# Stage boundaries reordered in a graph network kernel: dense blocks one turn ahead, two chunks finished inside the last layer

### Which function is being tuned?

```python
def attention(x, e, src, dst):
    hn = (x @ W_node).reshape(n, H, D);  he = (e @ W_edge).reshape(-1, H, DE)
    logits = leaky_relu(w_k[src] + w_q[dst] + w_e, 0.01)
    ex = exp(logits - segment_max(logits, dst)[dst])
    attn = ex / segment_sum(ex, dst)[dst]
    return segment_sum(hn[src] * attn, dst) + bias + x

def gcn_conv(h, W, b):                     # edges and one self loop for each node
    xw = h @ W;  norm = dis[row] * ew * dis[col]
    return segment_sum(xw[row] * norm, col) + b

x = layernorm(x + attention(x, edge_attr, src, dst))
h = gcn_conv(x, W0, b0)
for W, b in ((W1, b1), (W2, b2)):
    h = gcn_conv(relu(h), W, b)
out = layernorm(x + relu(h))
```

### What does the change do?

Each layer does the 14 blocks of turn 0 before its first chunk, and turn j then does the blocks of turn j + 1, so that the last turn has none. The carry chain is cut in two: its input is copied straight after the last scan, and its way out and back lie around the last chunk's matmuls. In layer 3, chunks 0 and 1 are loaded again and finished behind chunks 24 and 25. In the attention stage the scan's factors `AB` and the reciprocals `RD` move from SBUF to PSUM, and the transposes of a chunk go through two PSUM banks in halves of four and three, each copied by itself.

```diff
+EARLY = (24, 25)
-        AB, B = sb("AB", [P, SW, C1]), sb("B", [P, SW, C1])
+        B = sb("B", [P, SW, C1])
+        UL1 = sb("UL1", [P, C, D])
-        RD = sb("RD", [P, H, C])
-        TRP = [flat[:, 0:W], flat[:, 1024:1024 + W]]
+        TRP = ps[:, 0, :], ps[:, 1, :]
+        AB = flat[:, 1024:1024 + SW * C1].rearrange("p (f t) -> p f t", t=C1)
+        RD = ps[:, 7, 448:448 + H * C].rearrange("p (h t) -> p h t", t=C)
...
# SyncE: loads and stores
-                def four(j):
+                def four(j, blocks=True):
                     for b in range(R4):
-                        for s in BEFORE[b]:
-                            block(j, s)
+                        if blocks:
+                            for s in BEFORE[b]:
+                                block(j + 1, s)
...
-                turns(sp, NB4 - 1, four)
-                four(NB4 - 1)
+                for s in range(TURN):
+                    block(0, s)
+                turns(sp, NB4 - 2, four)
+                four(NB4 - 2)
                 for m in range(BLOCKS - LAG, BLOCKS):
                     block_stores(m, m)
+                if l == 2:
+                    for k in range(2):
+                        need(l_out[1][k], 2 * HALF + 16)
+                        final_load(k, k)
+                four(NB4 - 1, blocks=False)
...
# TensorE (ScalarE and VectorE have the same order of turns)
-                def gcn_four(j):
+                def gcn_four(j, blocks=True):
                     for b in range(R4):
-                        for s in BEFORE[b]:
-                            dense(j, s)
-                        gcn(j * R4 + b, b % 2, j * 2 + b // 2)
+                        k = j * R4 + b
+                        if blocks:
+                            for s in BEFORE[b]:
+                                dense(j + 1, s)
+                        if isinstance(k, int) and k == CH - 1:
+                            chain_out(2 + l, SL)
+                        gcn(k, b % 2, j * 2 + b // 2)
...
-                turns(pe, NB4 - 1, gcn_four)
-                gcn_four(NB4 - 1)
+                for s in range(TURN):
+                    dense(0, s)
+                turns(pe, NB4 - 2, gcn_four)
+                gcn_four(NB4 - 2)
                 for s in range(drain):
                     dense(TURNS, s)
-                chain(2 + l, SL)
+                gcn_four(NB4 - 1, blocks=False)
+                chain_home(2 + l, SL)
...
# ScalarE, attention: the copies of the transposes
-                fn(TS[(1, 2, 0)[i]][:, b % 2].rearrange("p q m -> p (q m)"), TRP[(3 * b + i) % 2], ACT.Copy).then_inc(S["g_ev"], 1)
+                for h, (q0, q1) in enumerate(((0, 4), (4, 7))):
+                    act.wait_ge(S[("g_trd", "g_tre", "g_trx")[i]], k * 2 + h + 1)
+                    fn(TS[(1, 2, 0)[i]][:, b % 2, q0:q1, :].rearrange("p q m -> p (q m)"), TRP[h][:, 0:(q1 - q0) * P], ACT.Copy).then_inc(S["g_ev"], 1)
...
# VectorE
+                    if isinstance(k, int) and k == CH - 1:
+                        v.tensor_copy(LS[:, 0:D], SS[:, 1, 0:D, C]).then_inc(S["chain_in"], 1)
...
+                        if isinstance(k, int) and k == CH - 1:
+                            carry_sums(2 + l, SL)
                         rows_of(k, b, j)
+                        if l == 2 and isinstance(k, int) and k in EARLY:
+                            finish(EARLY.index(k), EARLY.index(k), 0)
+
+                for s in range(TURN):
+                    dense(l, 0, s)
+                sums(0, 0, 0)
+                turns(dve, NB4 - 2, gcn_four, step, each)
+                gcn_four(NB4 - 2)
                 for s in range(drain):
                     dense(l, TURNS, s)
-                v.tensor_copy(LS[:, 0:D], SS[:, 1, 0:D, C]).then_inc(S["chain_in"], 1)
+                gcn_four(NB4 - 1, blocks=False)
...
             def finish_four(j):
                 for b in range(R4):
                     k = j * R4 + b
-                    finish(k, b, j)
+                    if not isinstance(k, int) or k >= len(EARLY):
+                        finish(k, b, j)
```

More of the change, by code:

```diff
@@ L214, in build @@
         XO = rows_sb[:, 0:TURN * WIDE].rearrange("p (s t f) -> p s t f", s=TURN, f=D)
-        UL = (UU[:, 1], AB[:, :, :].rearrange("p f t -> p (f t)")[:, 0:W].rearrange("p (t f) -> p t f", f=D))
+        UL = (UU[:, 1], UL1[:, :, :])
         DH = sb("DH", [P, 2, WIDE])
@@ L250, in build @@
         ew_p = flat[:, 3072 + D * C1:3072 + D * C1 + C]
-        est_p = ps[:, 6, 0:4 * C].rearrange("p (i t) -> p i t", t=C)
-        b2_p = ps[:, 6, 64:64 + D]
+        V = flat[:, 2048:2048 + W].rearrange("p (t f) -> p t f", f=D)
+        est_p = flat[:, 2048 + W:2048 + W + 4 * C].rearrange("p (i t) -> p i t", t=C)
+        b2_p = flat[:, 2048 + W + 4 * C:2048 + W + 4 * C + D]
         names = """consts_set zeroed loaded_dst loaded_idx loaded_w filled ends_loaded seam_set weights_ready
@@ L412, in gat_load @@
                 if not (isinstance(k, int) and k < 1):
-                    need(S["g_tre"], k)
+                    need(S["g_tre"], k * 2)
                 sp.dma_start(XD4[:, b], slots(xd_dram, k)).then_inc(g_in[b % 2], 16)
@@ L447, in _, with final_load @@
             store_normed(CH - 1, 1)
+            def final_load(k, b):
+                if not (isinstance(k, int) and k < 2):
+                    need(S["f_o"], k - 1)
+                sp.dma_start(UL[b], slots(u_dram, k)).then_inc(g_in[b], 16)
+                sp.dma_start(EA[:, b], slots(x1_dram, k)).then_inc(g_in[b], 16)
             for l in range(3):
@@ L546, in _ @@
                 need(l_out[1][b], 3 * HALF)
[L548 to L552, removed]
             def final_four(j):
                 for b in range(R4):
-                    final_load(j * R4 + b, b % 2)
+                    k = j * R4 + b
+                    if not isinstance(k, int) or k >= 2:
+                        final_load(k, b % 2)
             turns(sp, NB4, final_four)
@@ L749, in _, with chain_out @@
             last.then_inc(S["rows_T"], 1)
-            def chain(n, SM, with_max=False):
+            def chain_out(n, SM, with_max=False):
                 pe.wait_ge(S["chain_in"], n + 1)
@@ L756, in chain, with chain_home @@
                 last.then_inc(S["chain_T"], 1)
+            def chain_home(n, SM, with_max=False):
                 pe.wait_ge(S["chain_back_in"], n + 1)
@@ L761, in chain @@
                 last.then_inc(S["chain_back"], 1)
-            chain(0, SM)
+            chain_out(0, SM)
+            chain_home(0, SM)
             pe.wait_ge(S["loaded_w"], WLOADS * 16)
@@ L829, in transposed @@
                 n = k * 3 + i
-                if not (isinstance(n, int) and n < 2):
-                    pe.wait_ge(S["g_ev"], n - 1)
-                pairs_T(TRP[(3 * b + i) % 2], rows_sb, S[signal])
+                for h, (q0, q1) in enumerate(((0, 4), (4, 7))):
+                    since(S["g_ev"], n * 2 + h - 1)
+                    for q in range(q0, q1):
+                        last = tr(TRP[h][:, (q - q0) * P:(q - q0 + 1) * P], rows_sb[:, 2 * q:2 * q + 2, :].rearrange("p t f -> p (t f)"),
+                                  ident[:, :])
+                    last.then_inc(S[signal], 1)
             def products(k, b):
                 b2 = b % 2
-                pe.wait_ge(S["g_ev"], k * 3 + 3)
+                pe.wait_ge(S["g_ev"], k * 6 + 6)
                 if not (isinstance(k, int) and k == 0):
@@ L862, in _ @@
             gat_four(NB4 - 1)
-            chain(1, SM, with_max=True)
+            chain_out(1, SM, with_max=True)
+            chain_home(1, SM, with_max=True)
             for l in range(3):
@@ L1016, in sources @@
                 if not (isinstance(k, int) and k < 1):
-                    act.wait_ge(S["g_trx"], k)
+                    act.wait_ge(S["g_trx"], k * 2)
                 fn(XC, G[:, b, :, 0:D], ACT.Copy).then_inc(S["g_xc"], 1)
             def evac(k, b, i):
-                act.wait_ge(S[("g_trd", "g_tre", "g_trx")[i]], k + 1)
                 if not (isinstance(k, int) and k < 2):
                     act.wait_ge(S["g_lg"], k - 1)
-                fn(TS[(1, 2, 0)[i]][:, b % 2].rearrange("p q m -> p (q m)"), TRP[(3 * b + i) % 2], ACT.Copy).then_inc(S["g_ev"], 1)
+                for h, (q0, q1) in enumerate(((0, 4), (4, 7))):
+                    act.wait_ge(S[("g_trd", "g_tre", "g_trx")[i]], k * 2 + h + 1)
+                    fn(TS[(1, 2, 0)[i]][:, b % 2, q0:q1, :].rearrange("p q m -> p (q m)"), TRP[h][:, 0:(q1 - q0) * P], ACT.Copy).then_inc(S["g_ev"], 1)
             def deviation(k):
@@ L1071, in _ @@
                 gat(k, k % R4, k // R4, last=(k == CH - 1))
-            deviation(CH - 1)
             def seam_exp(n, *tiles):
@@ L1087, in _ @@
             seam_exp(2, wS[:, :], wC[:, :])
+            deviation(CH - 1)
             seam_norm(1)
@@ L1124, in last_layer, with finish @@
                     square(m - 2, DH[:, s % 2], XO[:, (s - 2) % TURN].rearrange("p t f -> p (t f)"), "c_sq", "c_u")
```

(80 more changed lines are left out.)

### Where does the old version spend its time?

One profiled execution on the slowest core, in us unless ns is written; L12 is line 12 of the kernel. 1 busy time (PEld: TensorE's weight loads), 2 busy tenths in 40 slices (PEclk: granted clock), 3 DMA queues, 4 the chain that ended last, 5 costly groups with the idle time before them and its releaser, 6 DMA issues.

```text
span 3301.7 us, 43000 instructions
## 1 busy us (share of the span) xinstructions
PE 1623.5 (49%) x10241; PEld 1391.1 (42%) x10241; DVE 1950.0 (59%) x3695; ACT 1170.5 (35%) x2657; POOL 2416.3 (73%) x2458
## 2 busy tenths in 40 slices
PE   3666664454545366666637566655666663000000
PEld 2665554444445255555535455544555552000000
DVE  6877785788877544444434544435777776634330
ACT  2666664444444233333313233323445442100000
POOL 6777777777777377777667777747777773777777
PEclk9999997656666577777767777767888886555555
DMA  5777774444444356666546666655777774212210
GB/s 144 223 219 210 215 219 114 140 143 140 148 137 124 107 188 202 196 202 202 171 138 214 192 200 198 204 172 177 252 236 253 247 254 146 96 65 76 66 64 19
DMA packets 291949, 554.04 MB, mean 168 GB/s; under 512 B 65759, under 2 KB 74205, under 8 KB 291838
## 3 DMA queue, kind: packets, MB, share of 16 engines
q1 hardware_dynamic: 216254, 478.05, 41.8%
q0 software_dynamic: 75584, 74.78, 11.4%
HBM read 309.38 MB, written 245.87 MB: 168 GB/s over the span
## 4 chain that ended last, share of the span: by engine, by line
POOL 42%; issue 15%; DMA 7%; DVE 3%; PE 1%; POOLq 1%; ACT 0%; SPq 0%; DVEq 0%; ACTq 0%
POOL GX L619 30%; POOL out_rows L663 11%; DMA GX<-tab_dram,ix 6%; DVE B L1556 0%; POOL G L619 0%; POOLq L663 0%; POOL ix L581 0%; DVE SS L1558 0%; DMA pre_dram<-PR 0%; DMA tab_dram<-yrow,seam_i 0%; PE ps L880 0%; PE ps L875 0%; DMA prow<-pre_dram,seam_i 0%; PE ps L929 0%; DVE SS L1442 0%
## 5 line engine op out<-in xcount | busy, mean ns | idle before, releaser
L619 POOL DMA_INDIRECT GX<-tab_dram,ix x1176 | 1186.1, 1009 | 354.1 <-issue 340.0
L619 POOL DMA_INDIRECT G<-in_x,ix x392 | 433.8, 1107 | 117.9 <-issue 116.8
L663 POOL DMA_INDIRECT out_rows<-G,ix x392 | 385.5, 983 | 167.3 <-issue 117.0
L619 POOL DMA_INDIRECT GX<-in_x,ix x392 | 380.1, 970 | 118.1 <-issue 115.3
L1554 DVE COPY B<-SS 128x64 f32<-128x64 f32 x84 | 20.6, 245 | 509.7 <-DMA GX<-tab_dram,ix 509.7
L741 PE MATMUL ps<-ident,G 128*128 128x128 f32 x1564 | 265.7, 297 | 46.6 <-DMA G<-tab_dram 26.7
L1104 ACT ACTIVATE rows_sb<-DH 128x512 f32<-128x512 f32 x196 | 122.1, 623 | 420.9 <-DVE DH L1525 420.9
L913 PE MATMUL ps<-W1b,TS 128*128 128x128 f32 (+1 forms) x782 | 134.5, 328 | 192.6 <-DVE DH L1525 192.6
L913 PE MATMUL ps<-W0b,TS 128*128 128x128 f32 (+1 forms) x782 | 132.3, 324 | 187.8 <-DVE DH L1525 187.8
L741 PEld LDWEIGHTS ps<-ident,G 128*128 128x128 f32 x1564 | 201.9, 155 | 53.5 <-issue 49.2
L741 PE MATMUL ps<-ident,PR 128*128 128x128 f32 x392 | 89.2, 397 | 268.8 <-ACT PR L1018 268.5
(11 more groups left out here) (292 smaller groups left out, 4617.8 us busy)
## 6 DMA issues: line engine op xcount, KB each, us to landing
tab_dram<-rows_sb SPq DMA_DIRECT2D x291, 256.0 KB
G<-tab_dram SPq DMA_DIRECT2D x291, 256.0 KB
tab_dram<-Y SPq DMA_DIRECT2D x84, 448.0 KB, 2.6
IN<-tab_dram SPq DMA_DIRECT2D x84, 448.0 KB
pre_dram<-PR SPq DMA_DIRECT2D x84, 448.0 KB
IN<-srcT_dram SPq DMA_DIRECT2D x98, 256.0 KB, 4.3
G<-in_x SPq DMA_DIRECT2D x97, 256.0 KB
rows_sb<-tab_dram SPq DMA_DIRECT2D x97, 256.0 KB, 4.9
```

Of the source, the lines that this page charges most:

```text
L619: nc.gpsimd.indirect_dma_start(out=buf[:, b, t, :], out_offset=None, in_=table, in_offset=bass.IndirectOffsetOnAxis(ap=ix[:, b, t:t + 1], ...
L663: nc.gpsimd.indirect_dma_start(out=out, out_offset=bass.IndirectOffsetOnAxis(ap=ix2[:, b, t:t + 1], axis=0), in_=OB[:, b, t, :], in_offset ...
```

### How fast was the old version?

| what | us |
|---|---|
| median of 3 runs (lowest, highest) | 3299.8 (3297.88, 3303.4) |
| profiled execution, time | 3303.79 |
| profiled execution, span in the profile | 3301.7 |
| POOL busy, share of the span | 2416.3, 73% |
| DVE busy, share of the span | 1950.0, 59% |
| PE busy, share of the span | 1623.5, 49% |
| layer gathers (L619, 1,176): busy, issue gaps | 1186.1, 340.0 |
| final scatters (L663, 392): busy, issue gaps | 385.5, 117.0 |

### What happened to the run time?

Run time went down by 3.1%.

The changed kernel takes 3194.8 us (median of 4 runs, 3193.5 to 3199.1) against 3298.9 us: a ratio of 0.9687, with a 95% interval of 0.9672 to 0.9701, or 104 us less.

The account below looks back on a forecast made before the run. The prediction took POOL's gathers and scatters to bound the layers, so its standstill between stages counts. Its terms summed as 3299.8 - 16 - 2 - 46 + 3 = 3239 us; it predicted 3238 us, 8 in 10 between 3222 and 3258.

Parts of the forecast that it names:

- The step that failed: Attention stage: PSUM operands change no duration that waits; with its last two chunks at the old pace, 2 us gained.
- The gap ahead of the scatters: After layer 3's last gather: scatters start at about 2739 instead of 2788.3, 50 us less; net gain 46 us.
- The gaps between layers: Two layer boundaries: store of the sums starts about 3 us after the scan; 8 of 11 us counted each, 16 us.
- The gap behind the attention: Boundary after the attention stage: gains little, 2 us, because its last two chunks run on DVE at the old pace.
- The price of the blocks ahead: Fourteen blocks before each layer's first scan: about 49 us, less than four gather buffers' 73; 3 us added for layer 3 stalls.
- The way to the other side: Block burst limited by loads and stores, 5 us a block, holds each layer's gathers some 25 us: 3311 us; slower 0.03.
- The wait of 4 us for the third chunk: During the final scatters: chunk 2 ready at about 2779, two chunks of scatters done by 2775, so 4 us of waiting.

### Why the prediction missed

The direction and the mechanism of the reordering were right. The time was 43 us better than forecast, mainly because one step was wrong, and in part because two terms were small.

- **The step that failed** was the sentence that PSUM operands change no duration that waits, by which the attention stage was to gain only 2 us at its end. It holds for VectorE (DVE) alone: the attention scan takes 2.28 us before and after, the multiply by the reciprocals 1.79 and 1.78. But POOL bounds that stage, and its gathers ran beside those two instructions. Before, a gather that started while one of them read two SBUF inputs took about 2 us instead of 0.94; there were two such in nearly every one of the 28 chunks. The change puts one input of each in PSUM, the 392 gathers fall from 433.8 to 396.6 us, and their stage from 554.1 to 519.5. The runs show this: with both buffers put back into SBUF the gathers take 435.7 us (the kernel 3232.2), with the scan's factors alone put back 417.2 (3223.3), and with these in SBUF but the scan's other input in PSUM 393.5 (3196.9). A sign of it stood in the profile before: the attention gathers' mean was 1107 ns, while the gathers of destination rows, the same instruction, took 970 ns.
- **The gap ahead of the scatters**, forecast as 46 us less, measured 48.8. The wait of 4 us for the third chunk did not come: with no blocks between its steps the last chunk ends 14 us after the last gather instead of 23, and the third chunk is ready 9 us before POOL wants it. With the two early chunks undone alone, POOL waited 30.8 us there; so the rest of the reordering is worth 19 us and the early chunks 30.
- **The gaps between layers**, forecast as 8 us less each, measured 11.6 and 12.3 (35.0 to 23.4, 35.4 to 23.1). The term was mis-sized. The forecast was 11 us for an earlier store of the sums, less 3 for the seam rows. The sums could be read 15 us sooner: the store begins 11.7 us sooner behind the scan, the scan ends 2.4 us nearer to the last gather (5.4 instead of 7.8), and the store lands 1 us quicker. Of the 15, 3.4 us were lost again in the wait for the seam rows, close to the 3 forecast. No run undid this part alone.
- **The gap behind the attention**, forecast as 2 us less, measured 0.7 less.
- **The price of the blocks ahead**, forecast as 3 us in layer 3, measured 3.6; that the two agree is luck, for nothing stalled. In layer 3 the first scan came 45 us after the first gather, less than the 73 us of four chunks of gathers. The layer's gathers themselves got longer, 397.7 to 401.2 us busy. The trace shows where: the 27 gathers held by DVE's addition to the sums (`PR<-SS,IN`, two SBUF inputs) lost 26.2 us instead of 20.4, and those held by a shorter DVE instruction 2.8 instead of 5.2.
- **The way to the other side**, a burst of blocks that holds every layer's gathers to 3311 us, was not met: inside the layers POOL never waited more than 0.31 us for landed data. Its 25 us a layer did not follow from its 5 us a block either, since fourteen such blocks take 70 us, still less than 73.

The main cause of the outcome is that POOL, which issues every gather and scatter, stands still or is held 110 us less in the profiled execution: 48.8 us ahead of the scatters, 23.9 between layers, 34.6 inside the attention gathers, the rest small and of both signs. The forecast's terms add up to 61 us, and of the 49 us beyond it the attention gathers are 34.6. That these come from the placing of the operands, and that 30 of the 48.8 come from the two early chunks, is shown by runs; that the other 19 and the 23.9 come from the blocks ahead is read from the timelines alone. The gathers of layers 1 and 2, 3 us shorter each, ran between 509 and 515 us in all five kernels with the new order (513.7 and 514.7 before), so these 6 us may be chance.

### What carries over to other kernels?

When POOL issues indirect DMAs without a pause, its cost is not its own alone: look for DVE instructions with two SBUF inputs that are running when its long gathers start, and give one of the inputs a place in PSUM, which cost these DVE instructions no time here (2.28 and 1.78 us). Expect part of the gain back where the freed gathers meet other such instructions: here 60 us went and 24.5 came back. When stages are chained by a store, a seam and a load, put independent work ahead by a whole turn, so that the last turn holds only what the next stage waits for; and hand the bounding engine its first pieces from results that are already complete. Price a change of place not only on the engine that reads it but on the engine that bounds the stage.

### What did the runs show of the hardware?

A gather of 128 rows issued by POOL takes 0.94 us, and mostly about 2 us (1.9 to 3.0) when it starts while DVE runs the scan or the multiply with both inputs in SBUF; it then ends 0.68 to 0.76 us behind that instruction (758.55 + 1.79 to 758.95 + 2.09, and 771.25 + 2.28 to 771.76 + 2.53). A gather that had started earlier was not held: in the kernel before, 24 gathers that had started 0.12 to 0.80 us ahead of a scan and ran on into it took 0.94 to 0.95 us. The Trainium skill says in "GPSIMD Engine Reference", section "Key points", of GpSimd, which is POOL: "Shares its SBUF interfaces with VectorE — contention with DVE instructions in a 2-port perf mode or with two SBUF inputs." The trace agrees for two SBUF inputs, and puts the price at about 1.15 us for each meeting with the scan or the multiply (59.8 us in 52 gathers).

Much holding is left. Besides the 24.5 us in the attention stage, the three layers lose 66 us in each of the two kernels at the addition `PR<-SS,IN`, which the change leaves with two SBUF inputs: it holds 79 gathers in the changed kernel and 80 before, one for nearly each of the 84 chunks. One of them, in the changed kernel's timelines of DVE and of POOL, 1117 to 1121 us:

```profile
1117.78 1.67 DVE L1619 TENSOR_TENSOR PR<-SS,IN 128x896 f32<-128x896 f32 x1
```

```profile
1118.12 2.11 POOL L633 DMA_INDIRECT GX<-tab_dram,ix  x1 [0.30 <-issue]
```

Whether moving one of its inputs to PSUM would win any of these 66 us was not run; after the attention stage, where 60 us went and 24.5 came back, one would expect less than all of them.
